# A graph layer ahead of product-key attention on one core: the pair loop and the order of rows 1 to 3 ahead of the first steps

## The chip, the core and the metric

The kernel runs on one core of a Trainium2 chip. Its engines are TensorE (PE in the profile, with PEld for its weight loads), VectorE (DVE), ScalarE (ACT), GpSimd (POOL) and SyncE (SP), each with an instruction stream of its own; they meet at semaphores. The metric is device time in microseconds, the median of several runs; lower is better.

## What is computed

`x` has 3327 rows of 128 numbers, `adj` is a 3327 x 3327 matrix of 0 and 1. A graph attention layer comes first, a product-key attention with 8 heads second:

```python
    x = x + _L0_gnn_ref(_layernorm(x, axis=-1), adj, L0_gnn_W, L0_gnn_a)
    x = x + _L0_ffn_ref(_layernorm(x, axis=-1)[None], ...)[0]
# graph layer
    Wh = h @ W
    e = Wh1 + Wh2.T                       # then leaky relu
    scores = jnp.where(adj > 0, e, NEG_FILL)
    return jax.nn.elu(softmax(scores, axis=1) @ Wh)
# product-key attention, for each head and each row
    scores, idx = jax.lax.top_k(sim, 16)  # sim against two sets of 128 keys
    final_scores, pk_idx = jax.lax.top_k(score, 16)   # of the 256 sums
    k = einsum(softmax(final_scores), keys_table[ind])
    v = einsum(softmax(final_scores), values_table[ind])
    # causal attention of q = x @ Wq over these k and v, then @ Wo
```

## The kernel before, in words

The 3327 rows are 26 tiles of 128 (the last has 127). A "row" r of the graph below is one such tile of 128 rows against all 3327 columns; a "step" i is one tile of one head of the second layer. The first 52 steps work heads 0 and 1 in turn (step 2t is tile t of head 0, step 2t + 1 of head 1), since a tile can only be searched once its graph row is done; then the heads follow one after another, 208 steps in all. The order on each engine is written out by hand, and every engine keeps to it.

**Start.** `norm_pair` on DVE (lines 952 to 957) normalizes two tiles of x into `prT` and copies `Whx` of a pair out of PSUM (`wh_out`). PE turns the two tiles and multiplies them by W (`turn_pair`, `wh_pair`, lines 460 to 483); ACT copies the turned tiles and `wh2` out of PSUM (lines 682 to 697). The 13 pairs have two buffers. In DVE's loop pair u is normalized and then pair u - 1 copied.

**A graph row** r takes these steps: `row_mask1` (DVE, the adjacency turned into 0 or the mask value), `row_relu` (ACT, four pieces), `row_mask2` (DVE), `row_mask3` (DVE, four pieces that also find the row's maximum and give `gneg`), `row_out` (ACT: four pieces of exponentials, and between them the copies of the turned pieces that PE's `graph_row` then multiplies by Wh), `row_denominator` (DVE, waits for all four exponentials), `row_end` (DVE: adds the result to x, takes mean and variance), `deviations` (ACT), `row_norm` (DVE), `turn_norm2` (PE) and `norm2_out` (ACT). Only then can `find_sims` on PE and `sims_out` on ACT give the tile's similarities.

**A step** i on DVE: `mix(0)` to `mix(15)` sum the 16 gathered key and value rows of step i, and between them `search` finds the 16 best keys of step i + 2 and writes their row numbers `rowi`; POOL gathers the rows of step i + 2 as soon as `rowi` is there and step i's sum is done (lines 426 to 437): 16 indirect DMAs a step. In the steps 0 to 45 DVE, ACT and PE also work the graph rows 3 to 25 (`row_masked`, `row_ended`, `row_normed`, lines 281 to 291). SP loads row r's adjacency once PE has turned row r - 1 out of the buffer.

Rows 0, 1 and 2 are worked ahead of step 0 (DVE lines 1120 to 1140, ACT lines 766 to 783, PE lines 530 to 540). There row 2's sum is made right after row 1's on ACT and PE, and tile 1 is normalized and turned behind it; row 2 is normalized in step 0.

Of the kernel before, what the change touches and what calls it, by code (L numbers as in the profile page):

```python
# [5 lines left out]
def gat_then_product_key_attention(nc, x, adj, W, WT, a, wqpkT, keysT, Wq, kv_table, Wo, out):  # L6
# [15 lines left out]
    NT = -(-N // P)  # L22
    NP = NT * P
    REST = N - (NT - 1) * P
    AHEAD = 3
    DUO = 2 * NT
    SHORT = NT - 3
    PIECES = 4
# [8 lines left out]
    LOWEST = -3.4028234663852886e38  # L37
# [14 lines left out]
    with ctx:  # L52
# [236 lines left out]
        def row_normed(first, i):  # L289
            r = i // 2 + AHEAD - 1  # L290
            return r if first and i % 2 == 0 and r < NT else None

# [150 lines left out]
        def _(pe):  # L443
# [80 lines left out]
            def find_sims(x_tile, weights, place):  # L524
                mm(place, xT[:, x_tile * P:(x_tile + 1) * P], weights, start=True, stop=True).then_inc(sims_ps, 1)  # L525
# [9 lines left out]
            graph_row(1)  # L535
            graph_row(2)
            turn_norm2(1)
            pe.wait_ge(sims_ready, 2)
            find_sims(1, early_weights(0), psY[:, 0:PS * NK])
            pe.wait_ge(sims_ready, 3)  # L540

            def section(h, first, last):
# [77 lines left out]
                for i, there in steps_of(first, last):  # L620
                    m, e, w = row_masked(first, i), row_normed(first, i), weights_of(first, i)
                    if there(-3):
                        project(i - 3)
                    if there(3):
                        next_sims(i)
# [5 lines left out]
                    if there(-2):  # L631
                        attend(i - 2)
                    if e is not None:
                        pe.wait_ge(q_ready, i + 1)
                        turn_norm2(e)
# [22 lines left out]
        def _(act):  # L658
# [117 lines left out]
            row_relu(AHEAD)  # L776
            row_out(2)
            weights(1, 1)
# [3 lines left out]
            early_sims(2)  # L782
            deviations(3, slice(2, 3))

            def section(h, first, last):
# [4 lines left out]
                for i, there in steps_of(first, last):  # L790
# [7 lines left out]

                    late = not first and i == 1
                    if there(-1) and not late:  # L800
                        values()
# [59 lines left out]
                    if late:  # L861
                        values()
                    if e is not None:
                        norm2_out(e)
                    if m is not None:
                        row_out(m, lambda: weights(base + (i + 2), q))
                    if there(-1) and beside_row(first, i):
                        n_parts = len(parts((tile(first, i - 1) + 1) * P))
                    else:
                        n_parts = 0  # L870
# [30 lines left out]
        def _(dve):  # L901
# [49 lines left out]

            def norm_pair(u, b):

                dve.wait_ge(normT_ready, u + 1)
                normalize(u * 2, hn[:, b, 0, :])
                normalize(u * 2 + 1, hn[:, b, 1, :]).then_inc(norm_ready, 1)
                wh_out(u - 1, 1 - b)

            normalize(0, hn[:, 0, 0, :])
            normalize(1, hn[:, 0, 1, :]).then_inc(norm_ready, 1)  # L960
            pairs(dve, norm_pair, 1)
            wh_out(NT // 2 - 1, (NT // 2 - 1) % 2)

# [19 lines left out]

            def row_mask3(r):
                row, e = row_of(r), edges_of(r)
                best = LOWEST
                for k, (a, b) in enumerate(pieces):
                    if r in masked:
                        need(masked[r][k])
                    to = row[:, N:N + 1] if k == PIECES - 1 else gtop[:, k:k + 1]  # L990
                    m = step(v.tensor_tensor_reduce(out=row[:, a:b], in0=e[:, a:b], in1=row[:, a:b],
                                                    scale=1.0, scalar=best, op0=ALU.add, op1=ALU.max,
                                                    accum_out=to))
                    need(m)
                    best = to
                v.tensor_scalar(gneg[:, r % 2:r % 2 + 1], row[:, N:N + 1], ALPHA - 1.0, None, ALU.mult)\
                    .then_inc(gneg_ready, 1)
# [130 lines left out]
            row_norm(0)  # L1128
            row_mask3(2)
            search(0, 0, 0, nothing, nothing)  # L1130
            row_denominator(1)
            search(1, 1, 1, nothing, nothing)
            row_end(1)
            row_denominator(2)
            weigh2(weigh1(0, 0), 0)
            row_norm(1)
            row_end(2)
            row_mask1(AHEAD)
            row_mask2(AHEAD)
            restart()  # L1140

            def section(h, first, last):
                base, cbase = base_of(h, first), chunk_base(h, first)
                steps[0] = 0
                for i, there in steps_of(first, last):
# [3 lines left out]

                    def mix(k):  # L1150
                        if not there(0):
                            return
# [33 lines left out]
                    if m is not None:  # L1186
                        row_mask3(m)
                        tile_denominator()
                    mix(0)
# [11 lines left out]
                    def largest():  # L1201
# [10 lines left out]
                        if m is None:  # L1212
                            tile_denominator()
                        if m is not None:
                            row_denominator(m)

                    if there(2):
                        search(head_of(h, first, i + 2), base + (i + 2), q, mix, largest)
                    else:
                        if i < NT:  # L1220
                            largest()
                        for k in range(5, TOP):
                            mix(k)
                        if i >= NT:
                            largest()
# [47 lines left out]
```

## Time and profile before

| what | value |
|---|---|
| median of 3 runs | 4403.48 us (4402.01 to 4405.15) |
| the profiled execution's own time | 4403.85 us |
| its span in the profile | 4402.0 us, 1.85 us less |
| DVE busy | 3426.3 us, 78% |
| POOL busy | 3224.9 us, 73% (3328 gathers) |
| PE busy | 2735.7 us, 62% |
| ACT busy | 1907.3 us, 43% |
| granted clock of PE, mean | 0.815 |

The chain of work that ended last has 51% of the span on POOL's gathers and 20% on "issue", time in which an engine waited for nothing that the profile shows; DVE has 13%, PE 8%, ACT and DMA 4% each. In the table of slices POOL's first slice (the first 110 us) shows 0, all others 7. DVE shows 8 and 9 in the slices 2 to 12.

A row of a timeline gives start, duration, engine, line, operation, output and input, and in brackets how long the engine had been idle and what released it. Rows of one line that follow each other are merged with their count.

### The profile page before, as it was taken

How to read it: one execution, taken by the hardware profiler on the slowest of the kernel's cores; microseconds unless marked ns; L12 is line 12 of the kernel's file. 1: busy time of each engine (PE TensorE's matmuls, PEld its weight loads, DVE VectorE, ACT ScalarE, POOL GpSimd, SP SyncE). 2: the span in 40 equal slices, each digit the busy share in tenths (PEclk: the TensorE clock that was granted, in tenths of full speed). 3: DMA queues.
4: the chain of work that ended last, by engine and by line, in shares of the span. 5: the costliest groups of instructions: out<-in, count | busy, mean ns of one | idle time of the engine just before them, and what ended most of it. 6: DMA issues, size and time to landing. Idle time of an engine off the chain costs nothing.

```text
span 4402.0 us, 54871 instructions
## 1 busy us (share of the span) xinstructions
PE 2735.7 (62%) x14056; PEld 2029.5 (46%) x14056; DVE 3426.3 (78%) x12526; ACT 1907.3 (43%) x4419; POOL 3224.9 (73%) x3340
## 2 busy tenths in 40 slices
PE   5555667788874567545674567735675456745577
PEld 3444545566652455334452345523554244533455
DVE  5888899999876777777786777767777677877775
ACT  3444556677652345323452234522454234522345
POOL 0777777777777777777777777777777777777774
PEclk9667889999996789777896688957898678966789
DMA  3455545454333333333333333333333333333332
GB/s 84 119 139 133 141 133 143 130 140 131 107 107 105 106 106 106 107 106 106 106 107 106 105 106 106 108 105 106 106 106 108 106 106 106 106 108 109 109 109 74
DMA packets 173879, 490.07 MB, mean 111 GB/s; under 512 B 55117, under 2 KB 62923, under 8 KB 170219
## 3 DMA queue, kind: packets, MB, share of 16 engines
q0 software_dynamic: 159744, 436.42, 34.9%
q1 hardware_dynamic: 13802, 49.92, 4.5%
q8 instruction: 123, 2.02, 0.2%
q14 instruction: 210, 1.72, 0.1%
HBM read 484.42 MB, written 1.70 MB: 110 GB/s over the span
## 4 chain that ended last, share of the span: by engine, by line
POOL 51%; issue 20%; DVE 13%; PE 8%; DMA 4%; ACT 4%; SPq 0%; POOLq 0%; DVEq 0%; ACTq 0%
POOL gath L435 51%; DVE psV L1166 4%; DMA gath<-in_kv_table,rowi 4%; PE psO L575 2%; DVE rneg L1204 2%; PE psS L597 2%; PE psO L514 1%; PE psT L556 1%; ACT short L818 1%; ACT prT L660 1%; DVE part L1093 1%; ACT short L660 1%; PE psT L497 1%; ACT srow L720 1%; DVE srow L981 1%
## 5 line engine op out<-in xcount | busy, mean ns | idle before, releaser
L435 POOL DMA_INDIRECT gath<-in_kv_table,rowi x3328 | 3223.3, 969 | 1137.5 <-issue 996.9
L1166 DVE SCALAR_TENSOR_TENSOR psV<-gath,wmix,psV 128x256 f32<-128x256 f32 x2912 | 1396.2, 479 | 556.1 <-DMA gath<-in_kv_table,rowi 534.0
L575 PE MATMUL psO<-vals,prT 128*128 128x128 f32 x5616 | 942.3, 324 | 906.5 <-ACT prT L660 905.8
L575 PEld LDWEIGHTS psO<-vals,prT 128*128 128x128 f32 x5616 | 852.0, 233 | 975.9 <-ACT prT L660 915.1
L597 PE MATMUL psS<-keys,qT 128*128 128x512 f32 (+3 forms) x1568 | 824.6, 672 | 148.8 <-ACT keys L660 133.1
L660 ACT ACTIVATE prT<-psT 128x512 f32<-128x512 f32 (+3 forms) x979 | 514.4, 547 | 491.2 <-PE psT L556 391.2
L597 PEld LDWEIGHTS psS<-keys,qT 128*128 128x128 f32 x1568 | 297.8, 219 | 595.4 <-issue 240.5
L660 ACT ACTIVATE srow<-psS 128x512 f32<-128x512 f32 (+2 forms) x628 | 342.7, 553 | 410.5 <-PE psS L597 345.2
L556 PE MATMUL psT<-ident,srow 128*128 128x128 f32 x2256 | 373.2, 299 | 0.0
L760 ACT ACTIVATE fexp<-fin,fneg 128x16 f32<-128x16 f32 x208 | 63.5, 305 | 691.3 <-DVE fneg L1065 691.3
L1204 DVE TENSOR_REDUCE rneg<-srow 128x1 f32<-128x3072 f32 (+25 forms) x162 | 324.6, 2004 | 31.1 <-ACT srow L660 31.1
L1163 DVE TENSOR_SCALAR psV<-gath,wmix 128x256 f32<-128x256 f32 x208 | 101.4, 488 | 278.1 <-DMA gath<-in_kv_table,rowi 249.2
L556 PEld LDWEIGHTS psT<-ident,srow 128*128 128x128 f32 x2256 | 303.9, 158 | 0.0
L828 ACT ACTIVATE srow<-srow,rneg 128x3072 f32<-128x3072 f32 (+25 forms) x162 | 287.0, 1771 | 1.5 <-DVE rneg L1204 1.3
L583 PE MATMUL psQ<-ident,kvm 128*128 128x128 f32 x208 | 69.3, 333 | 338.2 <-DVE kvm L1166 337.2
L855 ACT ACTIVATE oS<-psO,rrec 128x128 f32<-128x128 f32 x208 | 76.2, 366 | 343.9 <-PE psO L575 243.8
L514 PE MATMUL psO<-Whx,prT 128*128 128x128 f32 x1352 | 194.7, 292 | 9.5 <-ACT prT L660 9.5
L583 PEld LDWEIGHTS psQ<-ident,kvm 128*128 128x128 f32 x208 | 32.0, 154 | 365.5 <-issue 364.5
L550 PE MATMUL psY<-wo_now,oT 128*128 128x128 f32 x416 | 111.6, 353 | 137.6 <-ACT oT L660 128.6
L514 PEld LDWEIGHTS psO<-Whx,prT 128*128 128x128 f32 x1352 | 179.3, 207 | 16.4 <-issue 16.1
L660 ACT ACTIVATE sims<-psS 128x256 f32<-128x256 f32 x205 | 78.7, 384 | 183.1 <-PE psS L525 183.1
L550 PEld LDWEIGHTS psY<-wo_now,oT 128*128 128x128 f32 x416 | 68.7, 207 | 182.4 <-ACT oT L660 172.8
(152 smaller groups left out, 4142.4 us busy)
## 6 DMA issues: line engine op xcount, KB each, us to landing
gath<-in_kv_table,rowi POOLq DMA_INDIRECT x3328
srow<-in_adj SPq DMA_DIRECT2D x24, 1455.6 KB, 9.2
srow<-in_adj SPq DMA_DIRECT2D x23, 207.9 KB, 10.5
out_x<-xs SPq DMA_DIRECT2D x25, 64.0 KB
keys<-in_adj SPq DMA_DIRECT2D x1, 1455.6 KB, 14.9
vals<-in_adj SPq DMA_DIRECT2D x1, 1455.6 KB
wq_now<-in_Wq SPq DMA_DIRECT2D x8, 64.0 KB, 2.4
wo_now<-in_Wo SPq DMA_DIRECT2D x8, 64.0 KB, 1.9
```

What stands on the lines that cost most here:

```text
L435: pool.indirect_dma_start(gath[:, q, k, :], None, kv_table, bass.IndirectOffsetOnAxis(ap=rowi[:, q, k:k + 1], axis=0))\
L514: one = mm(psO[:, 0:D], prT[:, n % 2, b * P:(b + 1) * P], Whx[:, j, 0:D], start=(j == 0), stop=(j == NT - 1))
L550: mm(ps_y, oT[:, :], wo_now[:, own(first, i), :], start=True, stop=True).then_inc(y_ps, 1)
L556: one = tr(psT[turn_parity(first, i, c)][:, b * P:(b + 1) * P], scores_of(first, i)[:, (c * C + b) * P:(c * C + b + 1) * P], ident[:, :])
L575: one = mm(psO[:, 0:D], prT[:, turn_parity(first, i, c), b * P:(b + 1) * P], vals[:, own(first, i), j, :], start=(j == 0), stop=(j == tile ...
L583: tr(ps_k, kvm[:, i % 2, 0:D], ident[:, :]).then_inc(k_ps, 1)
L597: one = mm(score_bank(first, i, c)[:, 0:w], qT[:, :], keys[:, own(first, i), c * CH:c * CH + w], start=True, stop=not diagonal)
L660: return nc.scalar.activation(dst, src, ACT.Copy)
L828: nc.scalar.activation(s[:, 0:w], s[:, 0:w], ACT.Exp, bias=rneg[:, 1 - q:2 - q], accum_out=rsum[:, 1 - q, 0:1])\
L1163: done[0] = step(v.tensor_scalar(dst, gath[:, q, 0, :], wmix[:, q, 0:1], None, ALU.mult))
L1166: one = v.scalar_tensor_tensor(dst, gath[:, q, k, :], wmix[:, q, k:k + 1], kv_sum, ALU.mult, ALU.add)
L1204: v.tensor_reduce(rneg[:, 1 - q:2 - q], scores_of(first, i - 1)[:, 0:(tile(first, i - 1) + 1) * P], AX.X, ALU.max, negate=True).then_inc(r ...
```

## The change

It has three parts. (1) DVE's start loop normalizes one pair further ahead: in body u it normalizes pair u and copies out pair u - 2 instead of u - 1. (2) Ahead of step 0, tile 1 is normalized, turned and searched for similarities ahead of row 2's exponentials on ACT and row 2's product on PE; on DVE the back half of row 2's `row_mask3` goes behind `search(0)`, and row 3 gets its `row_mask1` and `row_mask2` ahead of anything of row 2's sum. (3) Row 2's sum ends inside step 0: its denominator is taken there ahead of `mix(0)`, `row_end(2)` inside `search` ahead of `mix(9)`, `deviations` on ACT behind row 3's sum, and `row_norm(2)`, `turn_norm2(2)` and `norm2_out(2)` open step 1. Row 3's denominator moves behind step 0's search. No instruction that computes is added or taken away; line numbers behind the edits move by some 3 to 20.

```diff
--- before.py
+++ after.py
@@ -288,7 +288,7 @@
...
             r = i // 2 + AHEAD - 1
-            return r if first and i % 2 == 0 and r < NT else None
+            return r if first and (i == 1 or i > 0 and i % 2 == 0) and r < NT else None
 
...
@@ -533,10 +533,10 @@
...
             graph_row(1)
-            graph_row(2)
             turn_norm2(1)
...
             find_sims(1, early_weights(0), psY[:, 0:PS * NK])
+            graph_row(2)
             pe.wait_ge(sims_ready, 3)
...
@@ -621,6 +621,9 @@
...
                         project(i - 3)
+                    if e is not None and i == 1:
+                        pe.wait_ge(q_ready, i)
+                        turn_norm2(e)
                     if there(3):
...
@@ -630,7 +633,7 @@
...
                         attend(i - 2)
-                    if e is not None:
+                    if e is not None and i > 1:
                         pe.wait_ge(q_ready, i + 1)
...
@@ -774,13 +777,12 @@
...
             row_relu(AHEAD)
-            row_out(2)
             weights(1, 1)
...
             early_sims(2)
-            deviations(3, slice(2, 3))
+            row_out(2)
 
...
@@ -797,6 +799,8 @@
...
                     late = not first and i == 1
+                    if e is not None and i == 1:
+                        norm2_out(e)
                     if there(-1) and not late:
...
@@ -860,10 +864,12 @@
...
                         values()
-                    if e is not None:
+                    if e is not None and i > 1:
                         norm2_out(e)
...
                         row_out(m, lambda: weights(base + (i + 2), q))
+                    if first and i == 0:
+                        deviations(AHEAD, slice(AHEAD - 1, AHEAD))
                     if there(-1) and beside_row(first, i):
...
@@ -949,16 +955,20 @@
...
 
-            def norm_pair(u, b):
-
+            def normalize_pair(u, b):
                 dve.wait_ge(normT_ready, u + 1)
...
                 normalize(u * 2 + 1, hn[:, b, 1, :]).then_inc(norm_ready, 1)
-                wh_out(u - 1, 1 - b)
-
-            normalize(0, hn[:, 0, 0, :])
-            normalize(1, hn[:, 0, 1, :]).then_inc(norm_ready, 1)
-            pairs(dve, norm_pair, 1)
+
+            def norm_pair(u, b):
+
+                normalize_pair(u, b)
+                wh_out(u - 2, b)
+
+            normalize_pair(0, 0)
+            normalize_pair(1, 1)
+            pairs(dve, norm_pair, 2)
+            wh_out(NT // 2 - 2, (NT // 2 - 2) % 2)
             wh_out(NT // 2 - 1, (NT // 2 - 1) % 2)
...
@@ -981,10 +991,12 @@
...
 
-            def row_mask3(r):
+            def row_mask3(r, first=0, last=PIECES):
                 row, e = row_of(r), edges_of(r)
-                best = LOWEST
+                best = gtop[:, first - 1:first] if first else LOWEST
                 for k, (a, b) in enumerate(pieces):
+                    if not first <= k < last:
+                        continue
                     if r in masked:
...
@@ -993,6 +1005,8 @@
...
                     best = to
+                if last < PIECES:
+                    return
                 v.tensor_scalar(gneg[:, r % 2:r % 2 + 1], row[:, N:N + 1], ALPHA - 1.0, None, ALU.mult)\
...
@@ -1126,17 +1140,16 @@
...
             row_norm(0)
-            row_mask3(2)
+            row_mask3(2, last=PIECES // 2)
             search(0, 0, 0, nothing, nothing)
+            row_mask3(2, first=PIECES // 2)
             row_denominator(1)
...
             row_end(1)
-            row_denominator(2)
+            row_mask1(AHEAD)
+            row_norm(1)
+            row_mask2(AHEAD)
             weigh2(weigh1(0, 0), 0)
-            row_norm(1)
-            row_end(2)
-            row_mask1(AHEAD)
-            row_mask2(AHEAD)
             restart()
...
@@ -1148,6 +1161,8 @@
...
                     def mix(k):
+                        if first and i == 0 and k == 9:
+                            row_end(AHEAD - 1)
                         if not there(0):
...
@@ -1185,6 +1200,8 @@
...
                         row_mask3(m)
+                        if i == 0:
+                            row_denominator(AHEAD - 1)
                         tile_denominator()
...
@@ -1211,11 +1228,13 @@
...
                             tile_denominator()
-                        if m is not None:
+                        if m is not None and i > 0:
                             row_denominator(m)
...
                         search(head_of(h, first, i + 2), base + (i + 2), q, mix, largest)
+                        if first and i == 0:
+                            row_denominator(AHEAD)
                     else:
...
```

**DVE's pair loop** (`prT` is the normalized pair, `Whx` the copied product; lines 933 and 949 before, 939 and 955 now). Before:

```order
L933 TENSOR_SCALAR prT<-xs,mv,rstd 128x128 x2
L221 UNCONDITIONAL_BRANCH
L221 ISA
L933 ISA x2
L933 TENSOR_SCALAR prT<-xs,mv,rstd 128x128
L933 ISA x2
L933 TENSOR_SCALAR prT<-xs,mv,rstd 128x128
L949 ISA
L949 COPY Whx<-psS 128x258
```

and now:

```order
L939 TENSOR_SCALAR prT<-xs,mv,rstd 128x128 x6
L955 COPY Whx<-psS 128x258
L221 UNCONDITIONAL_BRANCH
L221 ISA
L939 ISA x2
L939 TENSOR_SCALAR prT<-xs,mv,rstd 128x128
L939 ISA x2
L939 TENSOR_SCALAR prT<-xs,mv,rstd 128x128
L953 REGISTER_ALU
L955 ISA
L955 COPY Whx<-psS 128x258
```

Ahead of the loop three pairs are normalized and one copied, where it was one pair and none; in the loop the copy behind a pair is of two pairs back.

**DVE between the second search and step 0's first sum** (`BN_AGGR` ends row 1; `gall`, `grec` are a denominator; `hn` the normalized tile; `wmix` the weights of step 0). Before:

```order
L1014 BN_AGGR mv<-stat 128x2 [waits dve_step]
L1001 TENSOR_REDUCE gall<-gsum 128x1 [waits g_exp]
L1003 RECIPROCAL grec<-gall 128x1 [waits dve_step]
L1107 RECIPROCAL frec<-fsum 128x1 [waits fexp_ready]
L1112 TENSOR_SCALAR wmix<-fexp,frec 128x16 [waits dve_step]
L933 TENSOR_SCALAR hn<-xs,mv,rstd 128x128 [waits norm2T_ps,rstd_ready]
L1008 SCALAR_TENSOR_TENSOR hexp<-hexp,hrow 128x128 [waits h_exp]
L1010 TENSOR_TENSOR xs<-xs,hexp 128x128 [waits dve_step]
L1012 BN_STATS stat<-xs 128x6 [waits dve_step]
L1014 BN_AGGR mv<-stat 128x2 [waits dve_step]
L974 TENSOR_SCALAR srow<-srow 128x3327 [waits adj_loaded0]
L981 SCALAR_TENSOR_TENSOR srow<-wh,srow 128x831 [waits g_relu]
```

and now:

```order
L1028 BN_AGGR mv<-stat 128x2 [waits dve_step]
L984 TENSOR_SCALAR srow<-srow 128x3327 [waits adj_loaded0]
L939 TENSOR_SCALAR hn<-xs,mv,rstd 128x128 [waits norm2T_ps,rstd_ready]
L991 SCALAR_TENSOR_TENSOR srow<-wh,srow 128x831 [waits g_relu]
L991 SCALAR_TENSOR_TENSOR srow<-wh,srow 128x832 [waits g_relu] x3
L1121 RECIPROCAL frec<-fsum 128x1 [waits fexp_ready]
L1126 TENSOR_SCALAR wmix<-fexp,frec 128x16 [waits dve_step]
L926 ISA [waits dve_step]
L1003 ISA srow,gtop<-srow 128x831
L1003 ISA gtop 128x1
L1003 ISA srow,gtop<-srow,gtop 128x832 [waits dve_step]
L1003 ISA gtop 128x1
```

Row 2's denominator and `row_end(2)` are gone from here, row 3's first mask stands ahead of the normalization of tile 1, its second behind it; row 2's denominator stands behind row 3's `row_mask3`, right ahead of step 0's first sum.

**ACT behind row 1's sum** (`fexp` are the weights of a search, `vals` holds row 2's exponentials until its sum is done, `sims` the similarities). Before:

```order
L748 ACTIVATE hexp<-hexp 128x128 [waits h_negative]
L760 ACTIVATE fexp,fsum<-fin,fneg 128x16 [waits fin_ready]
L711 ACTIVATE srow<-wh,Whx 128x831 [waits gneg_ready]
L711 ACTIVATE srow<-wh,Whx 128x832 x3
L720 ACTIVATE vals,gsum<-vals,gneg 128x1024 [waits grec_ready,gneg_ready]
L720 ACTIVATE vals,gsum<-vals,gneg 128x1024
L660 ACTIVATE prT<-psT 128x512 [waits t_ps,pv_done] x2
```

and now:

```order
L751 ACTIVATE hexp<-hexp 128x128 [waits h_negative]
L763 ACTIVATE fexp,fsum<-fin,fneg 128x16 [waits fin_ready]
L714 ACTIVATE srow<-wh,Whx 128x831 [waits gneg_ready]
L714 ACTIVATE srow<-wh,Whx 128x832 x3
L763 ACTIVATE fexp,fsum<-fin,fneg 128x16 [waits fin_ready]
L679 ACTIVATE lnv<-mv,epsc 128x1 [waits var_ready]
L681 ACTIVATE rstd<-lnv 128x1 [waits lnv_ready]
L663 ACTIVATE xT<-psQ 128x128 [waits norm2T_ps]
L663 ACTIVATE sims<-psY 128x256 [waits sims_ps,top_done]
L723 ACTIVATE vals,gsum<-vals,gneg 128x1024 [waits grec_ready,gneg_ready]
```

Tile 1's deviation, its turned copy and the similarities of step 2 stand ahead of row 2's exponentials.

## Rows read from the trace of the kernel before

**Rows 1.** Waits of POOL, whole span: waited for, us in total, times, longest.
```profile
POOL gath L435 <- DVE rowi L1102: 140.6, 55, 108.2
```

**Rows 2.** Timeline of POOL: start, us, what, idle before and its releaser.
```profile
110.46 1.12 POOL L435 DMA_INDIRECT gath<-in_kv_table,rowi  x1 [108.23 <-DVE rowi L1102]
...
139.45 1.56 POOL L435 DMA_INDIRECT gath<-in_kv_table,rowi  x1 [0.30 <-issue]
...
143.19 1.18 POOL L435 DMA_INDIRECT gath<-in_kv_table,rowi  x1 [0.30 <-issue]
...
161.10 0.95 POOL L435 DMA_INDIRECT gath<-in_kv_table,rowi  x1 [7.98 <-DVE rowi L1102]
...
204.46 1.11 POOL L435 DMA_INDIRECT gath<-in_kv_table,rowi  x1 [0.30 <-issue]
```

**Rows 3.** Timeline of DVE in the pair loop.
```profile
27.64 0.43 DVE L949 COPY Whx<-psS 128x258 f32 x1 [2.71 <-PE psQ L475]
28.34 0.61 DVE L933 TENSOR_SCALAR prT<-xs,mv,rstd 128x128 f32 x2 [0.27 <-issue]
```

**Rows 4.** Timeline of PE in the pair loop and at its end.
```profile
24.98 0.48 PE L464 MATMUL psT<-ident,prT 128*128 128x128 f32 x1 [1.30 <-DVE prT L933]
...
26.32 1.06 PE L475 MATMUL psQ<-prT,oS 128*128 128x256 f32 x2
29.00 0.47 PE L464 MATMUL psT<-ident,prT 128*128 128x128 f32 x1 [1.62 <-DVE prT L933]
...
63.38 0.47 PE L464 MATMUL psT<-ident,prT 128*128 128x128 f32 x1 [1.29 <-DVE prT L933]
...
64.72 1.06 PE L475 MATMUL psQ<-prT,oS 128*128 128x256 f32 x2
65.57 1.06 PE L473 MATMUL psS<-Wsb,prT 128*128 128x129 f32 x4
```

**Rows 5.** Window in the loop: us, PE, PEld, DVE, ACT, POOL busy, PEclk, DMA, GB/s.
```profile
45.00:64.00 19.00, 11.98 (x42) 8.38 (x41) 4.98 (x15) 3.84 (x10) 0.00 (x0) 1.00 0.00 0
```

**Rows 6.** Timeline of DVE from row 2's mask to step 4.
```profile
97.66 0.34 DVE L933 TENSOR_SCALAR hn<-xs,mv,rstd 128x128 f32<-128x128 f32 x1
97.91 1.02 DVE L991 CUSTOM_DVE_ANT_0 vals<-srow,vals 128x831 f32<-128x831 f32 x1
...
102.49 0.49 DVE L1028 MAX8 top<-sims 128x8 f32<-128x128 f32 x2
...
111.52 0.16 DVE L1001 TENSOR_REDUCE gall<-gsum 128x1 f32<-128x4 f32 x1 [2.05 <-ACT keys L720]
...
119.79 0.18 DVE L1014 BATCH_NORM_AGGREGATE mv<-stat 128x2 f32<-128x6 f32 x1
129.15 0.16 DVE L1001 TENSOR_REDUCE gall<-gsum 128x1 f32<-128x4 f32 x1 [9.18 <-ACT vals L720]
...
134.93 0.46 DVE L933 TENSOR_SCALAR hn<-xs,mv,rstd 128x128 f32<-128x128 f32 x1 [5.09 <-ACT rstd L678]
...
136.26 2.07 DVE L974 TENSOR_SCALAR srow<-srow 128x3327 f32<-128x3327 int32 x1
138.26 3.81 DVE L981 SCALAR_TENSOR_TENSOR srow<-wh,srow 128x831 f32<-128x831 f32 x4
...
147.14 0.49 DVE L1163 TENSOR_SCALAR psV<-gath,wmix 128x256 f32<-128x256 f32 x1
...
197.97 0.23 DVE L1102 TENSOR_SCALAR rowi<-rowf,hoff 128x16 uint32<-128x16 f32 x1
```

**Rows 7.** Timeline of ACT: row 0's similarities and row 2's exponentials.
```profile
100.15 0.38 ACT L660 ACTIVATE sims<-psY 128x256 f32<-128x256 f32 x1 [1.31 <-PE psY L525]
...
120.27 1.13 ACT L720 ACTIVATE vals<-vals,gneg 128x1024 f32<-128x1024 f32 x1
...
133.87 0.31 ACT L748 ACTIVATE hexp<-hexp 128x128 f32<-128x128 f32 x1
```

**Rows 8.** Timeline of DVE in step 5.
```profile
247.92 0.49 DVE L1166 SCALAR_TENSOR_TENSOR psV<-gath,wmix,psV 128x256 f32<-128x256 f32 x1 [7.65 <-DMA gath<-in_kv_table,rowi]
```

## The prediction

> **What bounds the kernel now.** I read the waits of POOL first, because its gathers hold half of the chain that ended last. POOL waited for row numbers 140.6 us in 55 waits [rows 1]. 108.2 of that is the start: the first gather begins at 110.46. 8.0 more is at 161.10, where step 2's numbers are late [rows 2]. The 53 waits left hold 24.4 us, of which 53 x 0.30 = 15.9 is the 0.30 that stands ahead of any gather [rows 2]. So from 161 us on POOL gathers nearly without a pause, and its stream is the kernel's length. The kernel gets shorter by what step 2's first gather comes earlier, as long as DVE keeps ahead of it. It does: DVE waits for gathers itself soon after, 7.65 us at 247.92 [rows 8].
>
> Below, times are those of the trace of before; what the pair loop saves, A, comes off all that stands behind it.
>
> **Part 1, the pair loop.** PE begins pair 2's turns at 24.98 and pair 12's at 63.38 [rows 4], so a pair takes 3.84 us. PE waits in each: 1.30 and 1.62 for DVE's normalization [rows 4], and DVE waited 2.71 for PE's product ahead of its copy [rows 3]. It is a ring: normalize, turn and multiply, copy, normalize the next. With the copy two pairs back, the ring is walked once in two pairs: the copy comes 2.66 behind the turns (24.98 to 27.64), the next normalization 0.70 behind that, PE's turns 0.66 later (28.34 to 29.00) [rows 3, 4], 4.02 in all, 2.01 a pair. Then PE is the bound: 1.34 from the turns to the second product (24.98 to 26.32) and 0.85 for that one, as the next product shows that stands right behind it (64.72 to 65.57) [rows 4]. That is 2.19. ACT has 3.84 us of work in 19 us, about five pairs [rows 5], 0.8 a pair, and bounds nothing. The clock granted to PE is 1.00, the 2.4 GHz level, with PE 63% busy (11.98 of 19) [rows 5], so there is no higher level to win.
>
> What the trace doesn't show is the loop's branch on PE. On DVE the row behind the branch has 0.27 of idle [rows 3], once in two pairs, 0.14 a pair; on PE it may be hidden. I take 2.25 a pair; the ends are 2.15 (the turns close up when PE doesn't pause) and 2.60 (no overlap between pairs, 26.32 + 1.06 - 24.98 = 2.40, and the branch and a bit). The Trainium skill's "Advanced Engine Details and Errata", under Control Flow Timing, gives about 108 ns for a compare-and-branch: by it a pair is 2.24 and A 17.3, by DVE's 0.27 it is 2.33 and A 16.4.
>
> Ten pairs save 10 x (3.84 - 2.25) = 15.9. The step into the loop saves up to one such wait more, 0 to 1.6; I take 1.3, since pair 2 now only waits for PE. **A = 17.2** (12.4 to 18.5). Nothing behind the loop is short of data: no transfer ran from 45 to 64 us (DMA share 0.00) [rows 5], so the adjacency of rows 0 to 2 is there.
>
> **Part 2, the first gather.** Row 2's third mask took from 97.91 to 102.49, 4.6 us, and the first search stood behind it [rows 6]. With only half of it ahead (to 100.2) the search waits for the similarities, which ACT has at 100.15 + 0.38 [rows 7]. It starts at 100.6, 1.9 earlier, and so does the first gather (108.6). The half that moves, 2.3 us, ends at 109.9; DVE then waited for row 1's exponentials until 111.52 with 2.05 of idle [rows 6], which hides it. Row 3's relu waits for its `gneg` too and starts later still. Without that cover it would cost 2.3 on search 1, whose numbers POOL needs only behind step 0's 16 gathers, 20 us at 0.95 + 0.30 each [rows 2].
>
> The half mask now runs beside the first gathers. A gather beside row 3's third mask took 1.18 where one beside its second took 1.56, and 0.95 is usual [rows 2]. So the price is 0.2 to 1.2 (two at 0.61). I take 0.4. The Trainium skill's "GPSIMD Engine Reference", under Specifications, says that GpSimd shares its SBUF interfaces with VectorE and contends with instructions that have two SBUF inputs; the third mask has two, so by that rule it is the 1.2, and the whole gain 0.8 less. Masks 1 and 2 of row 3 also run earlier, beside the same two steps of gathers as before: no change.
>
> **Part 3, step 2.** DVE waited 9.18 us for row 2's exponentials and 5.09 for a deviation queued behind row 2's sum [rows 6]. Both go. Row 1 ends at 119.97, row 3's first mask (2.07) at 122.0 [rows 6]. ACT was free for row 2 at 120.27 [rows 7] and now first does weights and deviation, about 1 us; so the normalization of tile 1 runs at 122.0. Row 0's took 2.9 from there to its similarities (97.66 to 100.53, with PE after a pause, as here) [rows 6, 7]. Row 2's exponentials start at 124.8, 4.5 later, and end 8.9 later, at 133.6 (120.27 to 129.15) [rows 6, 7]. DVE meanwhile has row 3's second mask (3.8), weights (0.4) and third mask (4.6) and comes to the denominator at 131.2: a new wait of 2.4. `mix(0)` starts at 134.0, not 147.14 [rows 6]: 13.1 earlier. Step 0 has `row_end(2)` more (about 1.1: four instructions like the one at 119.79 [rows 6]) and row 3's denominator less (about 0.3). `row_end(2)` stands 8 us into the step, at 142; its input is there at 133.87 + 0.31 + 4.5 = 138.7 [rows 7]. So step 2's numbers would let POOL start at 161.10 - 13.1 + 0.8 = 148.8. POOL ended step 1 at 161.10 - 7.98 = 153.1, now 153.1 - 1.9 + 0.4 = 151.6, and starts at 151.9 behind the usual 0.30. **Step 2's gathers come 9.2 us earlier** (7.5 to 10), and DVE has 3.1 to spare.
>
> New is a wait at step 1: `row_norm(2)` needs the deviation behind row 3's sum. Row 3's exponentials start at about 139.4 (row 2's end 138.7 and two copies); a sum takes 13.9 on ACT (120.27 to 134.18) [rows 7], the deviation 0.6: 153.9. DVE comes at 148.6 and waits 5.3. Queued behind it are row 3's end, search 3 and row 4's masks, and on PE the similarities of step 4. DVE is then 6.0 ahead of before, where POOL is 9.2 ahead. The least spare is step 4's: numbers at 198.20 [rows 6], POOL free at 204.2 [rows 2], 6.0 less 3.2. So POOL doesn't stall, and at step 5 DVE's wait of 7.65 [rows 8] takes the 3.2 up. From there all is as before, 9.2 + A earlier; the later waits of [rows 1] stay.
>
> **Sum:** 17.2 + 9.2 = 26.4. The profiled execution took 4403.85, which gives 4377.5; the median of the runs is 0.4 lower: **4377 us**. By the rule of the two SBUF inputs it would be 4378.
>
> **Rivals.**
> - *The loop closes up less.* If PE's waits on registers and the branch show, a pair takes 3.0: A = 8.4 + 0.8 = 9.2, in all 18.4, 4385. For it: the trace never shows PE in this loop without a wait for DVE. Against: turns and products follow each other without a gap there. Chance 0.10.
> - *Step 2 stays late.* Its chain has six handovers between DVE, PE and ACT; if they take 3.1 more than I sum, the stall comes back us by us, up to all 8.0 less 0.3, and 17.2 + 1.9 - 0.4 = 18.7 is left, 4385. Chance 0.09.
> - *Part 1 doesn't do what it says.* The two buffers of `prT` could hold the normalization as the copy did (it waits for `normT_ready`, ACT's copy of two pairs back): A = 0, in all 9.2, 4394. Against: that copy is done a whole pair earlier. Chance 0.04.
> - *The clock.* With PE dense the granted clock could fall to the 1.2 GHz level in the loop; a pair then takes 2 x 2.19 = 4.4, A = -5, in all 4, 4399. For it: the page shows slices at 0.6 and 0.7. Against: those are slices with pauses; in the loop it is 1.00. Chance 0.05.
> - *Slower: gathers collide with masks.* In 23 rows (3 to 25) masks run beside gathers, and a gather beside the second mask costs 1.56 instead of 0.95 [rows 2]. If DVE's new place against POOL let three gathers more a row pay that, it is 23 x 3 x 0.61 = 42 us, and 4377 + 42 = 4419. It decides from 1.15 us a row on (26.4 / 23). Against: from step 5 on DVE is paced by the gathers again, so its place is the old one. Chance 0.02.
>
> **The numbers.** My forecast has 0.70: its own range is A from 14 to 18.5 and 7.5 to 10 for step 2, 4375 to 4382. With the first two rivals it reaches 4386, which leaves 0.11 out above; below, both upper ends together make 4375, and 2 us are for costs that I set too high. About 0.2% (8.8 us) is what a measurement of this kernel can tell from none. Faster by more: 0.70 + 0.10 + 0.09 + 0.04 = 0.93; within: 0.05, the clock; slower: 0.02.
>
> **What would show it.** The first gather at about 110.46 - 17.2 - 1.9 = 91.4; PE's turns 2.2 to 2.3 apart in the loop with no wait for DVE; step 2's first gather at about 134.7 with 0.30 ahead of it; DVE's waits for row 2's exponentials 2 to 3 instead of 9, and one of 5 at `row_norm(2)`; POOL's later waits unchanged. The prediction is wrong if PE's clock in the loop is under 1.00, if POOL idles at step 2, 3 or 4, or if the gathers of steps 0 and 1 take over 44 us.

## The result, and the profile after

The changed kernel took 4371.09 us (median of 4 runs, 4368.32 to 4372.76) beside 4402.74 of the kernel before (4401.91 to 4405.15): 0.9924 of it, 95% interval 0.9911 to 0.9936. It is faster by 31.65 us, where 26.4 was forecast, and it lies 1.9 us below the predicted range. The profiled execution took 4372.76, with a span of 4370.9.

POOL's waits for row numbers, whole span of the changed kernel, against [rows 1]:

```profile
POOL gath L435 <- DVE rowi L1116: 107.4, 61, 79.5
```

The first wait fell by 28.7. Its gathers, on POOL's timeline, against [rows 2]:

```profile
81.76 1.11 POOL L435 DMA_INDIRECT gath<-in_kv_table,rowi  x1 [79.54 <-DVE rowi L1116]
83.18 0.94 POOL L435 DMA_INDIRECT gath<-in_kv_table,rowi  x1 [0.31 <-issue]
...
91.93 2.37 POOL L435 DMA_INDIRECT gath<-in_kv_table,rowi  x1 [0.30 <-issue]
94.61 4.39 POOL L435 DMA_INDIRECT gath<-in_kv_table,rowi  x1 [0.31 <-issue]
99.30 1.24 POOL L435 DMA_INDIRECT gath<-in_kv_table,rowi  x1 [0.30 <-issue]
...
127.15 0.95 POOL L435 DMA_INDIRECT gath<-in_kv_table,rowi  x1 [0.30 <-issue]
```

The first gather begins 28.70 earlier, and step 2's (127.15) 33.95 earlier with the usual 0.30 ahead of it: the stall of 7.98 is gone. Between the two lie 45.39 us; before it was 50.64, or 42.96 without the stall (7.98 less the usual 0.30). The 2.4 more come from the gathers at 91.93 and 94.61: they took 4.9 longer than two usual ones, where before the three slowest gathers of these steps took 2.5 longer than three usual ones.

PE's timeline in the pair loop, against [rows 4]:

```profile
23.84 0.42 PE L464 MATMUL psT<-ident,prT 128*128 128x128 f32 x1
...
25.13 1.06 PE L475 MATMUL psQ<-prT,oS 128*128 128x256 f32 x2
25.98 0.42 PE L464 MATMUL psT<-ident,prT 128*128 128x128 f32 x1
...
26.41 0.84 PE L473 MATMUL psS<-Wsb,prT 128*128 128x129 f32 x4
27.09 0.60 PE L475 MATMUL psO<-prT,oS 128*128 128x256 f32 x2
...
29.30 0.33 PE L464 MATMUL psT<-ident,prT 128*128 128x128 f32 x1 [0.47 <-DVE prT L939]
...
32.34 0.33 PE L464 MATMUL psT<-ident,prT 128*128 128x128 f32 x1 [0.49 <-DVE prT L939]
```

The first pairs are 2.14 apart (23.84 to 25.98), with no wait for DVE: the forecast's loop (2.25, lower end 2.15). Then, at about 26.7, the same instruction gets faster: L475 takes 1.06 at 25.13 and 0.60 at 27.09. From there two pairs take 3.04, and PE waits for DVE again, 0.47 to 0.49 in each two pairs. The longer duration, 1.06, is that of the whole loop of before [rows 4]. I read this as follows: before's loop ran at TensorE's lower level, 1.2 GHz, and the denser loop is raised to 2.4 GHz. Experiments 3 and 4 test that reading. The windows of the changed kernel (columns as [rows 5]) don't show it:

```profile
20.00:27.00 7.00, 6.16 (x24) 5.05 (x25) 3.27 (x11) 2.03 (x6) 0.00 (x0) 1.00 1.01 250
28.00:41.00 13.00, 11.06 (x73) 8.55 (x72) 8.43 (x26) 6.25 (x18) 0.00 (x0) 1.00 0.45 98
41.00:53.00 12.00, 0.80 (x6) 0.40 (x4) 11.30 (x18) 8.17 (x11) 0.00 (x0) 0.62 0.00 0
```

The granted clock reads 1.00 on both sides of the change of speed. DVE's timeline of the changed kernel, against [rows 3, 6]:

```profile
41.95 0.43 DVE L955 COPY Whx<-psS 128x258 f32<-128x258 f32 x1 [0.52 <-PE psO L475]
...
65.98 0.29 DVE L1022 SCALAR_TENSOR_TENSOR hexp<-hexp,hrow 128x128 f32<-128x128 f32 x1 [1.17 <-ACT hexp L751]
...
92.32 1.86 DVE L984 TENSOR_SCALAR srow<-srow 128x3327 f32<-128x3327 int32 x1
94.10 0.34 DVE L939 TENSOR_SCALAR hn<-xs,mv,rstd 128x128 f32<-128x128 f32 x1
94.35 3.83 DVE L991 SCALAR_TENSOR_TENSOR srow<-wh,srow 128x831 f32<-128x831 f32 x4
...
105.14 0.16 DVE L1015 TENSOR_REDUCE gall<-gsum 128x1 f32<-128x4 f32 x1 [1.78 <-ACT vals L723]
...
124.11 0.35 DVE L939 TENSOR_SCALAR hn<-xs,mv,rstd 128x128 f32<-128x128 f32 x1 [4.36 <-ACT rstd L681]
```

The loop's last copy starts at 41.95; before it was 67.64. So in this profile the loop gives 25.69, the way from there to the first gather 3.01 more, and step 2 another 5.25 (7.68 of stall less 2.43 of slower gathers). Of these 33.95 the gathers have 31.65 left at step 46.

### The profile page after: what moved, and what is told of

Read it like the earlier page. It is cut to its first block, busy times and chain, and to the rows that moved or that the text cites. A ratio compares the mean times of both kernels' runs of the same rounds, so it can differ in the third digit from the quotient of the medians.

```text
span 4370.9 us, 54861 instructions
## 1 busy us (share of the span) xinstructions
PE 2725.8 (62%) x14056; PEld 2027.0 (46%) x14056; DVE 3424.6 (78%) x12526; ACT 1904.6 (44%) x4419; POOL 3228.0 (74%) x3340
## 4 chain that ended last, share of the span: by engine, by line
POOL 53%; issue 20%; DVE 12%; PE 7%; DMA 4%; ACT 3%; POOLq 0%; SPq 0%; DVEq 0%; ACTq 0%
POOL gath L435 53%; DVE psV L1181 4%; DMA gath<-in_kv_table,rowi 4%; DVE rneg L1221 2%; PE psO L575 2%; PE psO L514 1%; PE psS L597 1%; ACT short L822 1%; DVE part L1107 1%; PE psT L497 1%; ACT short L663 1%; PE psT L556 1%; ACT prT L663 1%; ACT srow L723 0%; DVE srow L991 0%
## 5 line engine op out<-in xcount | busy, mean ns | idle before, releaser
L435 POOL DMA_INDIRECT gath<-in_kv_table,rowi x3328 | 3226.4, 969 | 1104.3 <-issue 996.8
```

The lines of the kernel that those rows point to most:

```text
L435: pool.indirect_dma_start(gath[:, q, k, :], None, kv_table, bass.IndirectOffsetOnAxis(ap=rowi[:, q, k:k + 1], axis=0))\
```

## The experiments

**1. The loop alone.** The kernel before with DVE's loop of the change:

```diff
-                wh_out(u - 1, 1 - b)
+                wh_out(u - 2, b)
...
-            pairs(dve, norm_pair, 1)
+            normalize_pair(0, 0)
+            normalize_pair(1, 1)
+            pairs(dve, norm_pair, 2)
+            wh_out(NT // 2 - 2, (NT // 2 - 2) % 2)
```

> The kernel before with the loop over pairs of the change, and nothing else of the change. Theory (TensorE ran the loop of before at the 1.2 GHz level, and the denser loop brings it to 2.4 GHz): the turns of a pair are 0.21 us apart until about 27 us and 0.11 from there, the last copy of the loop starts at 42 (41.5 to 42.5; before 67.64, after 41.95), and the gain of 25.7 reaches the first gather (83 to 85; before 110.46) and the end: 4374 to 4379 us. The stall of 8 us ahead of step 2's gathers stays (7 to 9). Rival (the other parts of the change did part of it, by work that starts earlier on other engines): the loop ends later than 43.

It took 4378.84 beside 4403.91 of the kernel before: 0.9943 (0.9930 to 0.9957). The last copy starts at 41.31, 0.2 ahead of what was expected, the first gather at 83.89, and step 2 waits 7.06. TensorE was fast from about 25 on already, 2 us earlier than expected. The loop's gain, level included, belongs to this edit, and the stall at step 2 doesn't.

**2. The order alone.** The changed kernel with the loop of before (the diff above, reversed).

> The changed kernel with the loop over pairs of before. Theory: turns stay 0.21 us apart throughout, the last copy of the loop starts at 67.6, the first gather at 107.5 to 108.6 (1.9 by the prediction; 3.0 if what the trace of after shows belongs to the order and not to the clock), step 2's first gather a further 5 to 7.5 earlier with about 0.3 idle ahead of it, one gather of step 0 takes over 4 us beside the mask of row 3, and the kernel takes 4392 to 4396 us. Rival (the order is worth nothing without the faster loop): 4400 or more.

4397.98, 0.9984 (0.9975 to 0.9993): 5.9 less than before, and 2 more than the upper end of what was expected. Last copy 67.80, first gather 108.22 (2.24 earlier), step 2's 8.02 earlier; a gather took 3.69 beside row 3's second mask, where over 4 was expected. The two parts add up: 25.1 + 5.9 = 31.0 of 31.65.

**3. TensorE denser in the old order.**

```diff
                 wh_pair(u - 1, 1 - b)
+                for _ in range(6):
+                    tr(psY[:, 0:P], ident[:, :], ident[:, :])
```

> The kernel before, with six more transposes of the identity on TensorE behind each pair's products, into a bank that the loop does not use: the order on every engine is that of before, and TensorE has 1.3 us more to do in each pair, about what it waited. Theory of the clock's level: within the first few pairs the turns go from 0.21 us apart to 0.11, a pair takes 2.7 to 3.4 us in place of 3.7 to 4.0, the last copy of the loop starts at 56 to 63 (before 67.64), and the kernel gains 4 to 11 us (4392 to 4399). Rival (TensorE was at its higher level, the change's gain is its order alone): turns stay 0.21 apart, the added work costs time, the loop ends at 67.6 or later and the kernel takes 4403 or more.

PE's timeline of that kernel; L481 is the added work:

```profile
23.68 1.23 PE L481 MATMUL psY<-ident 128*128 128x128 f32 x6
25.20 0.33 PE L464 MATMUL psT<-ident,prT 128*128 128x128 f32 x1 [0.28 <-DVE prT L935]
...
28.13 0.33 PE L464 MATMUL psT<-ident,prT 128*128 128x128 f32 x1 [0.96 <-DVE prT L935]
```

More work makes the loop shorter: a pair takes 2.70 to 2.93 in place of 3.84, the last copy starts at 56.23, 11.4 earlier, and the kernel takes 4393.02, 0.9978 (0.9969 to 0.9987). The order is that of before on every engine but for the added work, which costs time and doesn't save any, so this is what the level gives. The rival, that the level was the higher one already, is out.

**4. The old loop, warmed only ahead of it.**

```diff
             pe.wait_ge(simw_ready, 2)
+            for _ in range(28):
+                tr(psY[:, 0:P], ident[:, :], ident[:, :])
```

> The kernel before with only the burst of 28 transposes ahead of its loop. If the level follows how continuously TensorE works: the first pairs' turns are 0.11 us apart, the loop's own waits (over 1 us in each pair) then bring 0.21 back within it, and the last copy of the loop starts between 58 and 66 (67.64 without the burst, 56.23 with work in every pair). Rival (the level, once reached, stays through the loop): 0.11 apart to the loop's end, last copy at 55 to 57.

PE's timeline, and two windows with the granted clock (columns as [rows 5]):

```profile
26.73 0.33 PE L466 MATMUL psT<-ident,prT 128*128 128x128 f32 x1 [1.62 <-DVE prT L935]
...
29.43 0.33 PE L466 MATMUL psT<-ident,prT 128*128 128x128 f32 x1 [1.28 <-DVE prT L935]
...
32.34 0.48 PE L466 MATMUL psT<-ident,prT 128*128 128x128 f32 x1 [1.59 <-DVE prT L935]
```

```profile
20.00:31.00 11.00, 6.04 (x34) 3.93 (x34) 3.76 (x13) 3.12 (x9) 0.00 (x0) 1.00 1.02 255
32.00:60.00 28.00, 17.76 (x61) 12.72 (x62) 7.26 (x23) 5.58 (x15) 0.00 (x0) 0.50 0.06 8
```

The loop starts fast and falls back after 29.43, with a wait of 1.28 to 1.62 in each pair ahead of that; last copy 62.91, 4403.18 beside 4408.04 of before (0.9991, 0.9982 to 1.0). Here the fall is recorded, and the loop reads 0.50, with turns of 0.48: the row that reads 1.00 in the loop of before [rows 4, 5]. So the 1.00 there didn't show the level. In these traces the reading is 1.00 from the start, with TensorE still idle, until the first fall is recorded (experiment 12 has the same in the kernel before).

**5. The changed kernel, warmed ahead of its loop** (the burst of experiment 4).

> The changed kernel, with 28 transposes of the identity on TensorE in its idle stretch ahead of the loop (14 to 20.7 us). Theory of the clock's level: the first pair's turns are 0.11 us apart already, and the loop ends 1.5 to 3 us earlier than the 41.95 of after; the first gather follows by the same. At the end 0 to 3 us are left of it (4368 to 4371), as the steps with the longest rows may be bound by VectorE and ScalarE and not by the gathers. Rival (the speed is set by the loop's own order): first turns 0.21 apart, loop end within 0.3 us of 41.95.

PE's timeline; L460 is the burst:

```profile
14.72 5.40 PE L460 MATMUL psY<-ident 128*128 128x128 f32 x28 [0.47 <-ACT simw L665]
20.33 0.33 PE L466 MATMUL psT<-ident,prT 128*128 128x128 f32 x1 [0.21 <-DVE prT L941]
```

Last copy 39.55, 2.4 earlier than in the first profile of the change and 1.4 earlier than in the second (40.99, experiment 8); first gather 80.08, 1.7 and 2.1 earlier. 4368.06, 0.9918 (0.9904 to 0.9931); the interval overlaps with the change's, so a gain in time isn't shown.

**6. A second burst, ahead of row 0 of the graph.** On top of experiment 5:

```diff
+            for _ in range(110):
+                tr(psY[:, 0:P], ident[:, :], ident[:, :])
             graph_row(0)
```

> The changed kernel with the burst of 28 transposes ahead of the loop and another of 110 between the loop and row 0 of the graph, where TensorE waits 12.4 us. Theory of the clock's level: row 0's first turns come 0.11 us apart (0.60 for four, after had 1.94 for eight and that four only from 57.8), VectorE's wait ahead of row 0's end (1.17 in after) goes to 0 to 0.3, the first gather comes 0.9 to 1.3 earlier than the 80.08 of the kernel with one burst, and the kernel takes 4363 to 4368 us. Rival: first gather within 0.3 of 80.08, as row 0's sum is late for another reason.

First gather 78.85, 1.23 earlier than with one burst; DVE's wait ahead of row 0's end was 0.24. 4366.34, 0.9910 (0.9895 to 0.9926). That wait also explains the 3.01 between loop and first gather. It was 2.35 before, 1.78 in experiment 2, 1.17 in the first profile of the change, 2.59 in the second (experiment 8) and 0.24 here. The way from the loop's last copy to the first gather, 42.82 before, got shorter by 2.40, 3.01, 1.59 and 3.95. Take off what the wait gave (0.57, 1.18, -0.24 and 2.11), and 1.83, 1.83, 1.83 and 1.84 are left. In the four other profiles with the old order (experiments 1, 3, 4 and 12) 0.01 to 0.03 is left. So the moved half mask gives 1.8 (1.9 forecast), and the rest goes with the wait for row 0, which is short where TensorE gets fast early in that row: the first fast turns come 3.6 us behind row 0's start in the first profile of the change, 6.3 in the second.

**7. Row 1's normalization ahead of row 3's masks.**

```diff
+            row_norm(1)
             row_mask1(AHEAD)
-            row_norm(1)
             row_mask2(AHEAD)
```

> The changed kernel with VectorE's normalization of row 1 ahead of the first mask pass of row 3, where the change has it between the two passes. Theory A (the gather of 4.39 us comes from how the normalization parts the two passes): the gathers beside them take 2.2 to 2.5, 1.3 to 1.6, 1.57 and 1.2 as in the runs with adjoining passes, the gathers of steps 0 and 1 take 42.5 to 43.2 together (after 45.4), step 2's first gather comes at 124.3 to 125.2 with 0.30 idle ahead of it (after 127.15), and VectorE waits 1.1 to 1.5 for the row's deviation. Theory B (where the gather falls in the second pass by chance decides): one gather of over 3 us can stay. At the end between 0 and 2.9 less than the changed kernel in this call.

Gathers beside the masks 2.60, 1.56, 1.57, 1.24; steps 0 and 1 took 43.43, a little over what was expected; step 2's first gather at 125.20; DVE waits 1.13. At the end 4369.85 (0.9921, 0.9907 to 0.9934), no less than the changed kernel measured beside it (4369.52, next).

**8. The changed kernel again**, without an edit.

> The changed kernel once more, unaltered, beside the others of this call. If what was lost between step 33 and step 46 (its gathers 34.7 earlier than before there, 31.65 here) belongs to the order, 2.5 to 3.5 is lost again, and a gather of 4 to 4.5 beside row 3's second mask pass appears again; if it is scatter of single runs, the loss differs by over 1.0 or the long gather is gone. Time 4368 to 4373.

The long gather is gone. POOL's timeline:

```profile
92.52 2.22 POOL L435 DMA_INDIRECT gath<-in_kv_table,rowi  x1 [0.30 <-issue]
95.05 1.82 POOL L435 DMA_INDIRECT gath<-in_kv_table,rowi  x1 [0.30 <-issue]
97.17 1.57 POOL L435 DMA_INDIRECT gath<-in_kv_table,rowi  x1 [0.30 <-issue]
```

The gathers lie 35.92 ahead of before at step 33 and 34.21 at step 46: 1.7 lost, where the first profile lost 3.0. The loop's last copy starts at 40.99 and the first gather at 82.22, so here the loop gives 26.65 and the way to the first gather 1.59: between the two profiles of the change the split moves by 1.0 and 1.4, with the time at which TensorE gets fast. Time 4369.52, 0.9919 (0.9905 to 0.9932).

**9. The two together**: both bursts, and row 1's normalization first.

> The kernel with two bursts, with VectorE's normalization of row 1 ahead of the first mask pass of row 3. With the normalization between the two passes a gather of 3.7 or 4.4 us stood beside the second pass in 5 of 7 profiles, with adjoining passes in none. Theory (that the passes adjoin keeps the long gather away): longest gather beside the second pass 1.6, steps 0 and 1 take 42.5 to 43.5 (45.5 with two bursts alone), step 2's first gather at 121.5 to 122.7 (124.35), and the kernel is 0.9898 to 0.9912 of before (0.9910 with two bursts alone). Rival (chance): a gather over 3 us again, step 2's first gather later than 123.5.

POOL's timeline:

```profile
91.23 2.29 POOL L435 DMA_INDIRECT gath<-in_kv_table,rowi  x1 [0.30 <-issue]
93.83 1.57 POOL L435 DMA_INDIRECT gath<-in_kv_table,rowi  x1 [0.30 <-issue]
95.70 1.57 POOL L435 DMA_INDIRECT gath<-in_kv_table,rowi  x1 [0.30 <-issue]
97.57 1.24 POOL L435 DMA_INDIRECT gath<-in_kv_table,rowi  x1 [0.30 <-issue]
```

Steps 0 and 1 took 43.20 and step 2 starts at 121.76, both as expected. So a gather of 3.7 to 4.4 stood beside row 3's second mask in 5 of 7 profiles that have the normalization between the passes, and in none of 7 where they adjoin. That points to the parted passes; why such a gather waits there isn't shown. The time, 4365.29, is 0.9914 of before (0.9901 to 0.9928), just outside what was expected.

**10 and 11. What bounds the last rows.** The changed kernel with less work for DVE, then for ACT, in rows 19 to 25:

```diff
-                    if not first <= k < last:
+                    if not first <= k < last or r >= 19 and k in (1, 2):
```

> The changed kernel without two of the four quarters of the third mask pass in rows 19 to 25 (the steps from 32 on): the running maximum and the masked sum of these quarters are left out, and VectorE has 2 x 1.16 = 2.3 us less to do in each of 7 rows, 16 in all. Theory (from about step 34 to 46 the rows' chain through VectorE and ScalarE is the bound, not the gathers): the gathers' waits of after in this stretch (0.4, 0.8, 1.7, 0.4, 4.9, 4.8: 13 in all) shrink by 3 to 13 and the end comes 3 to 13 earlier than the changed kernel in this call. Rival (the gathers bind there too): less than 1.

```diff
                 a, b = N * k // PIECES, N * (k + 1) // PIECES
+                b = a + 64 if r >= 19 else b
```

> The changed kernel with ScalarE's relu of rows 19 to 25 cut to 64 columns in each of its four pieces (the rest of each row is left out): about 0.7 us less in each piece, 2.9 in each of 7 rows, 20 in all. Theory (in the last steps with rows ScalarE is the bound): VectorE's waits for the exponentials at 1039.8 and 1087.5 (3.5 and 3.3) and the gathers' waits of 4.9 and 4.8 become 1 to 3 shorter each, and the end comes 2 to 10 earlier than the changed kernel (4369.5 to 4371). Rival (the relu lies beside waits for TensorE; the ring of transposes, copies and products sets the time): less than 1 earlier.

DVE's wait for the exponentials and POOL's wait for the numbers behind it, in the changed kernel:

```profile
1039.83 0.16 DVE L1015 TENSOR_REDUCE gall<-gsum 128x1 f32<-128x4 f32 x1 [3.53 <-ACT srow L723]
...
1087.51 0.16 DVE L1015 TENSOR_REDUCE gall<-gsum 128x1 f32<-128x4 f32 x1 [3.29 <-ACT srow L723]
```

```profile
1044.56 0.94 POOL L435 DMA_INDIRECT gath<-in_kv_table,rowi  x1 [4.89 <-DVE rowi L1116]
...
1092.24 0.94 POOL L435 DMA_INDIRECT gath<-in_kv_table,rowi  x1 [4.81 <-DVE rowi L1116]
```

With half of the third mask left out, the same rows of DVE and POOL:

```profile
1037.97 0.16 DVE L1015 TENSOR_REDUCE gall<-gsum 128x1 f32<-128x4 f32 x1 [6.09 <-ACT srow L723]
...
1085.64 0.16 DVE L1015 TENSOR_REDUCE gall<-gsum 128x1 f32<-128x4 f32 x1 [5.62 <-ACT srow L723]
```

```profile
1042.70 0.95 POOL L435 DMA_INDIRECT gath<-in_kv_table,rowi  x1 [5.13 <-DVE rowi L1116]
...
1090.38 0.94 POOL L435 DMA_INDIRECT gath<-in_kv_table,rowi  x1 [4.80 <-DVE rowi L1116]
```

DVE's waits grew by 2.56 and 2.33, what it had less to do (2.3); POOL waits as long as with the change. The kernel took 4368.53, 1.0 less than the changed kernel measured beside it, where 3 to 13 were expected. So DVE is not the bound in the last rows. With the shorter relu DVE waits 1.74 and 2.93, POOL 2.23 and 4.39. In the second profile of the change these are 2.16 and 3.33, 3.51 and 4.82, so only a small part is clear of the scatter. The gathers gain 1.6 between step 33 and step 46, where the change lost 1.7 and 3.0. That makes ACT a likely part of the bound there, from one profile. The time shows none of it: 4371.10 beside 4408.04 of before, 0.9920 (0.9906 to 0.9933), where 2 to 10 less than the change was expected.

**12. The kernel before again**, without an edit.

> The kernel before once more, unaltered, for the scatter of its own profile. If what the changed kernels lose between step 33 and step 46 (0.1 to 3.0 us in seven profiles, against a gain of 0.3 and 1.1 with the loop alone) is scatter of single profiles, those of before differ by about as much: this one's step 46 lies 0.5 to 3 from the other's when both are set to agree at step 33. If it belongs to the order: within 0.3. Last copy of the loop at 67.6, turns 0.21 apart to its end.

1.0001 of the other runs of before (0.9992 to 1.001); last copy 67.73. In this profile a fall is recorded between the loop and row 0, and row 0 of the graph begins with these two rows, PE's timeline and a window (columns as [rows 5]):

```profile
80.01 1.94 PE L497 MATMUL psT<-ident,srow 128*128 128x128 f32 x8 [12.43 <-ACT srow L720]
```

```profile
80.00:84.00 4.00, 3.99 (x18) 3.70 (x19) 4.00 (x6) 3.21 (x6) 0.00 (x0) 0.50 0.00 0
```

The first profile of before has the same turns, 1.94 for eight at 79.92, and reads 1.00. Against the first profile of before its gathers lie 2.26 earlier at step 33 and 1.27 at step 46: the same kernel differs by 1.0 from profile to profile in this stretch.

## Why the prediction was wrong

**The step that failed** is in part 1: "The clock granted to PE is 1.00, the 2.4 GHz level, with PE 63% busy (11.98 of 19), so there is no higher level to win." The loop of before ran at 1.2 GHz. Filling its waits raised TensorE to 2.4 GHz, and A became 25.7 (26.7 in experiment 8) where 17.2 was forecast and 18.5 was the upper end. Experiment 3 shows the level's worth in the old order (11.4), experiments 4 and 12 that the reading of 1.00 doesn't tell it, experiment 5 that 1.4 to 2.4 more lie in the pairs that the change still runs slowly. Added up for the first profile: 26.4 + 8.5 that the loop gave above its forecast + 1.1 on the way to the first gather - 2.0 for slower gathers = 34.0 at step 2, of which 2.3 were lost by step 46. So the misses partly cancel, and the time came nearer to the range than A did. The trace of before had the answer. Row 0 of the graph, same shape, on its PE timeline:

```profile
83.62 1.06 PE L497 MATMUL psT<-ident,srow 128*128 128x128 f32 x4
...
85.98 0.60 PE L497 MATMUL psT<-ident,srow 128*128 128x128 f32 x4
```

The granted clock reads 1.00 there all along (79 to 92 us), while four turns go from 1.06 to 0.60. A turn at the head of a pair lasts 0.48 in the loop of before [rows 4], which is the slow kind: the fast one lasts 0.33. The Trainium skill's "TensorE: Matmul & The Clock Gate", under Seeing it yourself, warns that the trace's events of this clock have been seen to be unreliable and asks for a cross-check; the readings of 1.00 and 0.50 for the same durations agree with that.

**The ring itself was right.** Its price at the lower level is 2.14 between two pairs at the start of the loop (2.25 forecast, with 2.15 as the lower end, for turns that close up). At the higher level PE is no longer the bound but DVE's ring, at 3.04 for two pairs where 4.02 was worked out at the lower one. How long the new order takes at 1.2 GHz throughout wasn't measured, as a dense loop doesn't stay there.

**The rival on the clock** had the direction wrong: dense work raised the level, it didn't lower it.

**First gather: 1.9 forecast.** The moved half mask gave 1.8 (experiment 6). What comes on top, 1.2 in the first profile and -0.2 in experiment 8, is the wait for row 0, which depends on when TensorE gets fast in that row; the forecast didn't see it.

**The collisions: 0.4 taken, 0.2 to 1.2.** Mis-sized, and in the wrong place. The half mask ended at 82.89, so only the first gather ran beside it, and that cost nothing: 1.11 here, 1.12 for the first gather before. By the two-input rule of the Trainium skill's "GPSIMD Engine Reference", under Specifications, the forecast would have made it 1.2; the measurement decides. "Masks 1 and 2 of row 3 ... no change" was wrong: the gather at 94.61 ended at 99.00, after the whole second pass. Steps 0 and 1 took 45.39, over the 44 that the prediction named as a sign of being wrong: 2.4 more than before without the stall. In experiment 8 it was 0.4 more, so the size is a matter of the single run.

**Step 2: 9.2 beyond A forecast, 8.26 measured** (33.95 - 25.69): 1.1 more ahead of it, 2.0 less by the gathers. The stall went as forecast. DVE's numbers were written at 119.49; before, POOL began 0.83 behind them, so it could have begun at 120.3, 6.8 ahead of the 127.15 (3.1 forecast). The rival that step 2 stays late is out. The new waits are 1.78 (2.4 forecast) and 4.36 (5.3), and hidden, as forecast: POOL has its usual 0.30 ahead of steps 2, 3 and 4.

**"From there all is as before"** was nearly so. Between step 33 and step 46 the gathers of the kernels with the new order and all its work lost 0.1 to 3.0 against the first profile of before (3.0, 1.7, 0.9, 2.0, 0.1, 1.3 and, in experiment 2, 1.1); with the old order they moved by -1.0 to +1.1. The same kernel twice differs by 1.0 and 1.3. The seven lost 1.4 in the mean, and those with the old order, the first profile of before included, gained 0.1. That points to a cost of the order, about 1.5 by an estimate from these means, but with this scatter it stays open. DVE's masks don't bound the last rows (experiment 10); ACT may in part (experiment 11).

**The slower rival**, collisions in every row, is out: all 3328 gathers took 3226.4 us, 3223.3 before.

The kernels of experiments 6 and 9 are the shortest run here, but their intervals overlap with the change's, so the times don't show that they beat it; their profiles do, by 4 to 8 us at step 46 (37.90 and 39.23 ahead of before; the change 31.65 and 34.21).

## What to carry to other kernels

Read TensorE's level from how long one and the same shape takes at several places of the trace, and not from the granted clock alone, above all ahead of the first place where that clock changes. Closing the pauses of a loop on TensorE can give more than the pauses, since the closed loop may also be raised to the higher level (here 25.7 where the pauses alone were put at 17.2): make both levels cases of the prediction. The length of a chain of gathers is only known to the scatter of its collisions, here 2 us in steps 0 and 1 between two profiles of the same kernel.

## What the runs showed of the hardware that was not expected

- The granted clock read 1.00 for a loop whose turns last 0.48, and 0.50 for the same loop with the same turns once a fall had been recorded.
- Six transposes more in each pair made a loop of TensorE 11.4 us shorter.
- A gather that began 0.26 behind the start of VectorE's second mask took 4.39 and outlasted its 3.83; one that began 0.94 behind it, in experiment 5, took 0.94.
